# Projection units and attention tiles issued in turn within a step, in an attention-plus-FFN layer

### What does this kernel compute?

```python
xn = _layernorm(x, axis=-1)
# attention: 32 heads of 64, blocks of 64 tokens, 16 sink keys per head
qkv = xn @ Wqkv.T + bqkv
q, k, v = heads(...)
q, k = _rope(q), _rope(k)
s_band = einsum(Qb, Kband) * scale          # a band of three blocks, |qpos - kpos| <= 64
s_sink = einsum(Qb, sinks) * scale
p = softmax(concatenate([s_sink, s_band]))
O = einsum(p[..., :S], sinks) + einsum(p[..., S:], Vband)
s = O @ Wo.T + bo
# FFN, 2048 -> 8192 -> 2048
g = _silu((silu(gate) * up) @ w_down.T)
x = x + s * g
```

### What was edited?

The three lists are built together: within a step the k-th unit is followed by the k-th tile, until the shorter of the two runs out. On VectorE the tile's work falls into three entries, and the copies of tile j-1's transposes come after the normalization of tile j. The last tile's transposes, copies and products come at the end of the step, after its last unit. The instructions themselves, their buffers and the loads are the same.

```diff
+            def step_items(c):
+                U = unit_of_step[c] if c < 16 else []
+                P = p3_window(c)
+                items = []
+                for k in range(max(len(U), len(P))):
+                    if k < len(U):
+                        items.append(("u", unit_idx[U[k]]))
+                    if k < len(P):
+                        items.append(("p", P[k]))
+                return items, P
...
             for c in range(17):
-                if c < 16:
-                    for u in unit_of_step[c]:
-                        cTS += 1; ts_mm[unit_idx[u]] = cTS
-                for kind, j in win_seq(c):
...
+                items, P = step_items(c)
+                w0 = P[0] if P else 0
+                for kind, x in items:
+                    if kind == "u":
+                        tsched.append(("u", x))
+                        if units[x][0] == "qk":
+                            vsched.append(("u", x))
+                        ssched.append(("u", x))
                     else:
+                        j = x
+                        tsched.append(("sc", j))
+                        if j - 1 >= w0:
+                            tsched.append(("tp", j - 1))
+                        if j - 2 >= w0:
+                            tsched.append(("av", j - 2))
+                        vsched.append(("mx", j))
+                        vsched.append(("nm", j))
+                        if j - 1 >= w0:
+                            vsched.append(("ev", j - 1))
+                        ssched.append(("ex", j))
+                        if j - 2 >= w0:
+                            ssched.append(("oe", j - 2))
+                if P:
+                    w1 = P[-1] + 1
+                    tsched.append(("av", w1 - 2))
+                    tsched.append(("tp", w1 - 1))
+                    tsched.append(("av", w1 - 1))
+                    vsched.append(("ev", w1 - 1))
+                    ssched.append(("oe", w1 - 2))
+                    ssched.append(("oe", w1 - 1))
...
             def pm_vector(v):
                 TB.wait_all(v)
-                for c in range(17):
-                    if c < 16:
-                        for u in unit_of_step[c]:
...
-                    for j in p3_window(c):
+                for kind, x in vsched:
+                    if kind == "u":
...
+                    elif kind == "mx":
+                        j = x
                         ctx.wait(v, "TS", ts_sc[j])
...
+                    elif kind == "nm":
+                        j = x
                         ctx.wait(v, "SS", ss_ex[j])
...
+                    else:
+                        j = x
                         ctx.wait(v, "TS", ts_tp[j])
```

More of the change, by code:

```diff
@@ L389, in build_program2 @@
                 ostok[c] = (c % 2, oc_[c % 2])
[L391 to L403, removed]
             def p3_window(c):
@@ L408, in p3_window @@
                 return list(range((c - 1) * NT_OWN, c * NT_OWN))
-            for c in range(17):
-                if c < 16:
-                    for u in unit_of_step[c]:
-                        cTS += 1; ts_mm[unit_idx[u]] = cTS
-                for kind, j in win_seq(c):
[L415 to L418, removed]
-                    else:
-                        cTS += 1; ts_av[j] = cTS
@@ L421, in build_program2 @@
-            for c in range(17):
-                if c < 16:
-                    for u in unit_of_step[c]:
[L424 to L449, removed]
-                if kind == "u":
[L451 to L455, removed]
-                else:
-                    cSS += 1; ss_oe[x] = cSS
+            def step_items(c):
[8 more added lines that the diff above has]
+                return items, P
@@ new lines, in build_program2 @@
+            tsched = []
+            vsched = []
+            ssched = []
+            for c in range(17):
+                items, P = step_items(c)
[6 more added lines that the diff above has]
+                        ssched.append(("u", x))
+                    else:
+                        j = x
[19 more added lines that the diff above has]
+                    ssched.append(("oe", w1 - 1))
@@ new lines, in build_program2 @@
+            for kind, x in tsched:
+                cTS += 1
+                if kind == "u":
+                    ts_mm[x] = cTS
+                elif kind == "sc":
+                    ts_sc[x] = cTS
+                elif kind == "tp":
+                    ts_tp[x] = cTS
+                else:
+                    ts_av[x] = cTS
+            for kind, x in vsched:
+                if kind == "u":
+                    cVS += 1; vs_t1[x] = cVS
+                    cVS += 1; vs_rope[x] = cVS
+                    u = units[x]
+                    if u[0] == "qk" and u[1] >= 16:
+                        rope_done_of_chunk[u[1] - 16] = cVS
+                elif kind == "mx":
+                    cVS += 1; vs_mx[x] = cVS
+                elif kind == "nm":
+                    cVS += 1; vs_nm[x] = cVS
+                else:
+                    cVS += 1; vs_pt[x] = cVS
@@ new lines, in build_program2 @@
+            for i_, u in enumerate(units):
+                if u[0] == "v":
+                    pass
+            run = 0
+            vs_after_unit = [0] * NU
+            for i_, u in enumerate(units):
+                if u[0] == "v":
+                    vs_t1[i_] = 0
+                    vs_rope[i_] = 0
+            for kind, x in ssched:
+                cSS += 1
+                if kind == "u":
+                    ss_sw[x] = cSS
+                elif kind == "ex":
+                    ss_ex[x] = cSS
+                else:
+                    ss_oe[x] = cSS
@@ L569, in pm_tensor @@
                 MS.wait_all(t)
[L570 to L580, removed]
+                for kind, x in tsched:
+                    if kind == "u":
+                        emit_unit_mm(t, units[x])
+                    elif kind == "sc":
+                        p3_emit_scores(t, x)
+                    elif kind == "tp":
+                        p3_emit_tp(t, x)
+                    else:
+                        p3_emit_av(t, x)
@@ new lines, in pm_vector @@
+                for kind, x in vsched:
+                    if kind == "u":
+                        u = units[x]
+                        i = x
+                        _, oc, tsi, off, ln, li = u
+                        p = ps_qk[i % 2]
+                        sw = t2sw[i % 2]
+                        ctx.wait(v, "TS", ts_mm[i])
+                        if oc < 16:
+                            cs, ss_ = (ck_t[:, HALO + off:HALO + off + ln],
+                                       sk_t[:, HALO + off:HALO + off + ln])
+                            dst = q_f[:, oc, off:off + ln]
+                        else:
+                            cs, ss_ = (ck_t[:, off:off + ln],
+                                       sk_t[:, off:off + ln])
+                            dst = k_f[:, oc - 16, off:off + ln]
+                        ctx.inc(v.scalar_tensor_tensor(
+                            t1[:, 0:ln], p[:, 0:ln], bq_pc[:, oc:oc + 1], cs,
+                            OP.add, OP.mult), "VS")
+                        ctx.wait(v, "SS", ss_sw[i])
+                        v.scalar_tensor_tensor(
+                            m2[:, 0:ln], sw[:, 0:ln], bq_sw[:, oc:oc + 1], ss_,
+                            OP.add, OP.mult)
+                        v.drain()
+                        ctx.inc(v.tensor_add(dst, t1[:, 0:ln], m2[:, 0:ln]), "VS")
+                        v.drain()
+                    elif kind == "mx":
+                        j = x
@@ L633, in pm_scalar, with emit_oevac @@
             def pm_scalar(sc):
-                for kind, x in sc_sched:
+                def emit_oevac(i):
+                    c, qt = pairs[i]
+                    ctx.wait(sc, "TS", ts_av[i])
+                    if qt == 0 and c >= 2:
+                        OS.wait(sc, ostok[c - 2])
+                    sc.activation(o_buf[c % 2][0:64, qt * 128:(qt + 1) * 128],
+                                  ps_o[0:64, :], AF.Copy)
+                    ctx.inc(sc.activation(o_buf[c % 2][64:128,
+                                                     qt * 128:(qt + 1) * 128],
+                                          ps_o[64:128, :], AF.Copy), "SS")
+                for kind, x in ssched:
                     if kind == "u":
@@ new lines, in pm_scalar @@
+                    elif kind == "ex":
+                        j = x
+                        ctx.wait(sc, "VS", vs_mx[j])
+                        if j >= 2:
+                            ctx.wait(sc, "TS", ts_tp[j - 2])
+                        sc.activation(pA_bf[j % 2][:], psA[j % 2][:], AF.Exp,
+                                      bias=n2A[j % 2][:], scale=consts[:, 3:4],
+                                      accum_out=rsA[j % 2][:])
+                        ctx.inc(sc.activation(pB_bf[j % 2][:], psB[j % 2][:],
+                                              AF.Exp, bias=n2B[j % 2][:],
```

(4 more changed lines are left out.)

### Where does the old version spend its time?

One profiled execution on the slowest core, in us unless ns is written; L12 is line 12 of the kernel. 1 busy time (PEld: TensorE's weight loads), 2 busy tenths in 40 slices (PEclk: granted clock), 3 DMA queues, 4 the chain that ended last, 5 costly groups with the idle time before them and its releaser, 6 DMA issues.

```text
span 3106.1 us, 33192 instructions; the slowest of 8 cores (3052.0 to 3106.1 us)
## 1 busy us (share of the span) xinstructions
PE 2430.8 (78%) x11736; PEld 1125.9 (36%) x11736; DVE 840.1 (27%) x2545; ACT 546.5 (18%) x1360; POOL 136.7 (4%) x259
## 2 busy tenths in 40 slices
PE   2277657675767676675799999999999999999796
PEld 1133323232323232232344444444444444444343
DVE  4223332333232323324113021211203031212224
ACT  3132232323232323322100000000000000000010
POOL 0000000000000000000010100001010100000000
PEclk9986666676767676665799999999999999999895
DMA  2420010111111101100362443527162534534445
GB/s 96 78 43 18 18 24 18 24 21 24 24 24 24 24 18 21 27 4 4 58 102 39 85 74 68 95 43 120 28 104 39 87 70 68 95 55 82 115 75 190
DMA packets 50751, 173.06 MB, mean 56 GB/s; under 512 B 10144, under 2 KB 11296, under 8 KB 46368
## 3 DMA queue, kind: packets, MB, share of 16 engines
q0 software_dynamic: 41616, 135.03, 25.8%
q1 hardware_dynamic: 8976, 35.90, 3.4%
HBM read 293.34 MB, written 12.58 MB: 98 GB/s over the span
## 4 chain that ended last, share of the span: by engine, by line
PE 57%; DVE 15%; ACT 10%; DMA 9%; issue 6%; DVEq 2%; POOL 1%; ACTq 0%; SPq 0%; POOLq 0%
PE ps_d L829 15%; PE ps_g L803 11%; PE ps_u L815 11%; DMA wd_ib<-wd_pack 6%; PE ps_qk L505 5%; PE ps_s L971 4%; PE ps_qk L492 3%; ACT pB_bf L673 2%; ACT pA_bf L670 2%; DVE t L601 2%; DVE m L605 2%; DVE nmA L613 1%; DVE nmB L614 1%; ACT t2sw L648 1%; ACT t2sw L647 1%
## 5 line engine op out<-in xcount | busy, mean ns | idle before, releaser
L829 PE MATMUL ps_d<-h_ib,wd_ib 128*128 128x512 bf16 x2048 | 457.2, 387 | 39.9 <-DMA wd_ib<-wd_pack 39.9
L803 PE MATMUL ps_g<-xn_f,gbuf 128*128 128x512 bf16 x2048 | 465.1, 380 | 10.1 <-DMA gbuf<-wgu_pack 10.1
L815 PE MATMUL ps_u<-xn_f,ubuf 128*128 128x512 bf16 x2048 | 462.9, 379 | 0.0
L492 PE MATMUL ps_qk<-xn_f,wx 128*128 128x512 bf16 (+1 forms) x1280 | 280.4, 379 | 97.2 <-DVE q_f L609 50.5
L829 PEld LDWEIGHTS ps_d<-h_ib,wd_ib 128*128 128x128 bf16 x2048 | 203.2, 99 | 293.8 <-issue 61.9
L854 DVE TENSOR_TENSOR h_ib<-tg,ps_u 128x512 bf16<-128x512 f32 x128 | 88.0, 687 | 811.4 <-PE ps_u L815 811.4
L844 ACT ACTIVATE tg<-ps_g 128x512 f32<-128x512 f32 x128 | 76.4, 597 | 1241.8 <-PE ps_g L803 1241.8
L803 PEld LDWEIGHTS ps_g<-xn_f,gbuf 128*128 128x128 bf16 x2048 | 200.9, 98 | 253.2 <-issue 13.2
L815 PEld LDWEIGHTS ps_u<-xn_f,ubuf 128*128 128x128 bf16 x2048 | 200.4, 98 | 241.6
L536 PE MATMUL ps_tp<-id_bf,pA_bf 128*128 128x128 bf16 x128 | 34.1, 266 | 283.3 <-DVE pB_bf L625 283.3
L864 DVE TENSOR_TENSOR g_sb<-g_sb,ps_d 128x512 f32<-128x512 f32 x224 | 153.9, 687 | 278.9 <-PE ps_d L829 278.9
(11 more groups left out here) (94 smaller groups left out, 2086.4 us busy)
## 6 DMA issues: line engine op xcount, KB each, us to landing
gbuf<-wgu_pack POOLq DMA_DIRECT2D x64, 512.0 KB, 5.7
ubuf<-wgu_pack POOLq DMA_DIRECT2D x64, 512.0 KB, 6.2
wd_ib<-wd_pack POOLq DMA_DIRECT2D x64, 512.0 KB, 18.2
u_buf<-u_ext SPq DMA_DIRECT2D x17, 1024.0 KB, 7.1
wx<-wqkv_pack POOLq DMA_DIRECT2D x32, 512.0 KB, 6.1
wx<-v_pack POOLq DMA_DIRECT2D x8, 1024.0 KB, 9.7
wobuf<-wo_pack POOLq DMA_DIRECT2D x16, 512.0 KB, 5.3
out<-out_buf SPq DMA_DIRECT2D x8, 1024.0 KB, 5.3
```

The source lines that it names most:

```text
L492: ins = t.matmul(p[:, 0:ln], w[:, kc * 128:(kc + 1) * 128], src[:, kc, :], start=(kc == 0), stop=(kc == 15))
L803: ins = t.matmul(pg[:], gbuf[ic % 2][:, kc * 128:(kc + 1) * 128], xn_f[:, kc, HALO + tsx * 512:HALO + (tsx + 1) * 512], start=(kc == 0), s ...
L815: ins = t.matmul(pu[:], ubuf[ic % 2][:, kc * 128:(kc + 1) * 128], xn_f[:, kc, HALO + tsx * 512:HALO + (tsx + 1) * 512], start=(kc == 0), s ...
L829: ins = t.matmul(pd[:], wd_ib[:, ic, oc * 128:(oc + 1) * 128], h_ib[:, ic, tsx * 512:(tsx + 1) * 512], start=(ic == 0), stop=(ic == 7))
```

### What were the times without the change?

| What | Value |
|---|---|
| time, median of three | 3120.37 us (lowest 3102.66) |
| the profiled execution: its time, its span on the slowest core | 3107.61 us, 3106.1 us |
| TensorE matmul busy | 2430.8 us, 78% |
| VectorE busy | 840.1 us, 27% |
| ScalarE busy | 546.5 us, 18% |
| chain that ended last: PE, DVE, ACT, DMA | 57%, 15%, 10%, 9% |
| 100 to 1600 us: PE, DVE, ACT busy | 994.55, 483.38, 423.29 us |
| 100 to 1600 us: mean granted clock | 0.71 |
| 1700 to 3100 us: PE busy, granted clock | 1318.66 us, 0.96 |

### What did the forecast say?

VectorE's program order was taken to bound the projection and attention stretch. Savings of 168 us on transpose waits and 23 on V units made 191, less 10 for new waits: about 180 off 3,110, so 2,930 us, range 2,865 to 3,010.

### What happened to the run time?

The kernel now needs 7.6% less time.

The kernel became faster: the ratio to the kernel before is 0.9243, with a 95% interval of 0.9211 to 0.9276; the medians of ten runs each are 3118.51 us before and 2879.42 us after (ratios here and below leave disturbed runs out, and a median of all runs can hold some). The profiled execution took 2886.41 us, with a span of 2884.9 us on its slowest core. The FFN's first matmul starts at 1292.04 us where it started at 1516.29, 224 us earlier, so the stage that was changed holds the whole difference.

What follows compares the result with a forecast made beforehand.

Steps and rivals of the forecast that it cites:

- VectorE copies a tile's transposes one tile later: Attention tiles on VectorE: transpose waits of 200 us leave only 32 us, a tile falls to about 4.0 us, 168 saved.
- some 2 us for each of the 16 that are left: Last tile of each of 16 windows: VectorE still waits some 2 us for its transposes, 32 us in all.
- waits for scores and for exponentials on each tile: Attention tiles: VectorE waits in turn for the row maximum's scores, exponentials and transposes; only transposes were sized, 1.47 of 5.49 us.
- three of nine V units running beside tiles: Seven even steps: three V units of 2.2 us each run beside tiles, 46 us, of which half, 23, was counted.
- The first wait of the next step: Start of a step on VectorE: the first wait was expected to stay at 7.64 us.
- The 10 us taken off for new waits: Whole sum: 10 us subtracted from 191 us for new waits, leaving about 180 us.
- The opposite case: Tiles and units: clock stays 0.50, TensorE becomes the limit, 180 us given back, about 3,110 us; chance within 2% 0.05.

### Why was the prediction right, and where its sum fell short?

The forecast was 2,930 us, 180 us less than before, because VectorE would no longer wait for each attention tile's transposes. Below, an even step is one with nine V units, an odd step one without. The kernel came to 2879.42 us, with a ratio of 0.9243 (0.9211 to 0.9276), some 236 us less. The direction and the mechanism were right; the sum was 56 us short.

**The main cause is that VectorE copies a tile's transposes one tile later.** With that part alone, all projections still ahead of the tiles, the kernel took 0.9467 of before (0.9382 to 0.9551): 5.3% of the 7.6%, or 166 us of 3,106 (139 to 192). A tile fell from 5.49 to 4.0 us, and of 128 waits for transposes (200.1 us) 16 were left (44.1 us), 156 us less. The forecast had put 168 us on this, with some 2 us for each of the 16 that are left; they are 2.75 us, and in the changed kernel 11.44 us at the end of an even step, where six V units stand ahead of the last tile's transposes (104.2 us over all 16). The forecast had also named waits for scores and for exponentials on each tile. For scores VectorE waited only eight times, nearly all of it behind V units (141.1 us); the wait for exponentials, 1.48 us a tile, is there before and after (189.9 and 190.6 us).

The reason is the order in which VectorE takes its work. In the kernel before, the next tile's scores were ready while VectorE waited for the present tile's transposes, but the copies of these stood ahead of them. TensorE's timeline there shows it for the first tiles of a step: the second tile's scores end at 660.81 us, the first tile's transposes start at 663.61, and VectorE takes up its next work, the first tile's copies, at 664.67.

```profile
660.54 0.27 PE L527 MATMUL psB<-k_f,q_f 64*128 64x256 bf16 x1
663.61 0.22 PE L536 MATMUL ps_tp<-id_bf,pA_bf 128*128 128x128 bf16 x1 [2.80 <-DVE pB_bf L625]
```

The remedy was to put ready work ahead of the copies. The Trainium skill says that VectorE's queue is strictly first in, first out ("TensorE: Matmul & The Clock Gate", in "Architectural detail: the array is 16× 32×32, not 1× 128×128"); the trace agrees, for the wait went away by a change of order alone, with no operation made faster.

**The V units were mis-sized.** The forecast put 46 us on three of nine V units running beside tiles in seven even steps, and counted half, 23. Measured with all V units in one row again, the kernel took 0.9402 of before, so their place is worth 0.9402 - 0.9243 = 1.6%, about 49 us (the two intervals, 0.9321 to 0.9483 and 0.9211 to 0.9276, don't meet); by the timelines an even step falls from 82.19 to 75.48 us, 47 us over seven. It is two things:

- VectorE's waits for V units and what stands behind them fell from 20.7 to 15.5 us in an even step, mean of seven, 5.2 x 7 = 36 us, not 23. At the granted clock TensorE had no gap left there to fill: while the last tiles and the V units ran, it was busy 30.00 of 30.00 us, at a mean granted clock of 0.84.
- The first wait of the next step, which the forecast held at 7.64 us, fell to 4.86 us behind five of the seven even steps, and to 6.55 and 6.70 us behind the other two. V units now stand at the end of the even step, and the granted clock there is 1.00. Behind five of the seven the next Q unit's 16 matmuls took 3.63 us, behind two of them 5.31 us; behind an odd step, which ends with tiles, they took 5.40 us in a stretch at clock 0.63. With the V units in one row ahead of the last three tiles the mean wait was 6.95 us, now it is 5.36: 1.6 x 7 = 11 us.

**Q and K units in turn with tiles were given nothing, and are worth up to some 20 us.** In odd steps they did nothing to speak of (64.90 us with the late copies alone, 64.42 with Q and K units in turn as well and the V units in one row). In even steps this saved 2.8 us (85.00 to 82.19): 2.8 x 7 = 20 us. Of the 2.8 us, 2.0 are VectorE's wait for V units, which no longer wait 4.0 us themselves for VectorE to empty a projection buffer, and 0.8 the next step's first wait (7.74 to 6.95 us). The V units moved behind the fifth tile in the same run, and what each of the two brought is not shown apart; the two ratios (0.9467 and 0.9402) lie within each other's intervals, so the 20 us rest on the timelines. The Trainium skill says that where the busiest engine changes over time, interleaving the regimes may help ("Perfetto Trace Analysis", "Optimization Strategy"). Here it did so where V units gave TensorE a long stretch of its own, and hardly in the odd steps.

**The 10 us taken off for new waits were not needed.** The waits for scores that are new (31.9 us in the stage) lie beside the V units and are part of their price above. The sum by measured terms is 166 + 36 + 11 + 20 = 233 us, against 236 measured. The traces alone give the same picture: from the first projection matmul to the FFN's first the stage took 1365.7 us before, 1207.2 with the late copies alone, 1184.5 with Q and K units in turn and the V units in one row as well, and 1136.3 after: 159, 23 and 48 us less in turn.

**The opposite case did not come.** It was that TensorE's clock would stay at 0.50 and eat the gain. The mean granted clock from 100 us to the FFN's first matmul rose from 0.69 to 0.77. A higher clock has its share in the shorter first waits, some 11 us, but it isn't the main cause of the gain: with units and tiles in turn but the copies in their old place, the kernel had a higher clock than with the late copies alone (0.872 and 0.857 over the whole program) and took 0.9688 of before (0.9618 to 0.9758), which is slower.

### What carries over to other kernels?

Where one engine works through a fixed list, look at every wait in its repeated part and ask whether the list holds ready work behind it. If the buffers allow it, take the result one round later: here that moved four copies and was worth 5.3%, while the more visible part of the change, units and tiles in turn, was worth 3.1% by itself and 2.2 points more on top. Mixing two kinds of work paid here in the steps in which one engine had a stretch of work while another idled (85.00 to 75.48 us), hardly in the others (64.90 to 64.30 us), and left nothing to fill where that engine was busy all the time.

### What did the runs show of the hardware that was not expected?

What a step ends with bears on the clock of the next step's first unit, but doesn't settle it. In the kernel after, behind six V units with the clock at 1.00, 16 matmuls of 128x512 took 3.63 us in five of seven steps. In the other two they took 5.31 us: the clock was 1.00 until they began and 0.68 while they ran. Behind tiles alone the same 16 took 5.12 to 5.81 us in all seven (5.40 us in a stretch at clock 0.63). With units and tiles in turn but the copies in their old place, even steps end with V units too, and the first unit behind them took 4.71 to 5.31 us in all seven. What kept the clock up in the five is open. TensorE's matmuls in the kernel after:

```profile
341.05 5.31 PE L516 MATMUL ps_qk<-xn_f,wx 128*128 128x512 bf16 x16
...
596.20 3.59 PE L529 MATMUL ps_qk<-wx,xn_f 128*128 128x256 bf16 x16
602.64 1.92 PE L529 MATMUL ps_qk<-wx,xn_f 128*128 128x256 bf16 x16
...
617.48 1.92 PE L529 MATMUL ps_qk<-wx,xn_f 128*128 128x256 bf16 x16
...
623.12 3.63 PE L516 MATMUL ps_qk<-xn_f,wx 128*128 128x512 bf16 x16
...
685.61 5.40 PE L516 MATMUL ps_qk<-xn_f,wx 128*128 128x512 bf16 x16
```

And the granted clock in the stretches ahead of the first of these and while it ran, and around the last two:

```profile
337.30:340.90 3.60, 2.24 (x19) 1.27 (x18) 0.74 (x4) 0.93 (x3) 0.53 (x1) 1.00 0.22 32
340.90:346.30 5.40, 5.40 (x19) 2.09 (x18) 0.00 (x0) 0.54 (x2) 0.00 (x0) 0.68 0.58 127
611.00:621.00 10.00, 10.00 (x83) 7.26 (x81) 0.00 (x0) 2.41 (x7) 0.53 (x1) 1.00 0.01 2
621.00:626.80 5.80, 4.60 (x25) 2.08 (x25) 0.74 (x4) 0.60 (x3) 0.00 (x0) 1.00 0.65 136
684.20:691.00 6.80, 6.55 (x23) 2.62 (x23) 0.00 (x0) 0.54 (x2) 0.00 (x0) 0.63 0.10 39
```

V units differ in the same way: 3.59 us ahead of the seventh tile (596.20), 1.92 us ahead of the eighth (602.64). So the price of a matmul changes with the clock that it meets, and the order of the work can move that as well as the waits.
